# Node update of a four-layer graph network: own features in the same tile as the sums, one product of 128 rows

## The diff under test

The weights stand in one tile `w_c1` [128, 96], the half for the sums first. The column of ones of the messages comes last, so that `acc` holds the sums in rows 0 to 63 and the counts in row 64. In the node stage the count row is stored to DRAM; once that has landed, the own features are loaded in four pieces (tiles 0, 1 to 3, 4 to 7, 8 to 12) into rows 64 to 127 of `acc`, over the count row, and then the counts are loaded as [49, 128]. The hidden layer of a tile is one product of 128 rows. The ring `n0_xt` and the memset of the zero weight row are gone.

```diff
--- before.py
+++ after.py
@@ -107,8 +107,7 @@
         w_b = sb("w_b", [D, H])
         w_m2 = sb("w_m2", [H + 1, D])
         b_m1 = sb("b_m1", [H, 1])
-        w_c1x = sb("w_c1x", [D, HC])
-        w_c1a = sb("w_c1a", [D + 1, HC])
+        w_c1 = sb("w_c1", [2 * D, HC])
         b_c1 = sb("b_c1", [HC, 1])
         w_c2 = sb("w_c2", [HC + 1, D])
         w_g1 = sb("w_g1", [D, H1])
@@ -223,7 +222,7 @@
                 (w_b[:, :], P["L0_gnn_W_m1"][D:2 * D, :]),
                 (w_m2[0:H, :], P["L0_gnn_W_m2"]), (w_m2[H:H + 1, :], P["L0_gnn_b_m2"].unsqueeze(0)),
                 (b_m1[:, :], P["L0_gnn_b_m1"].unsqueeze(1)),
-                (w_c1x[:, :], P["L0_gnn_W_c1"][0:D, :]), (w_c1a[1:D + 1, :], P["L0_gnn_W_c1"][D:2 * D, :]),
+                (w_c1[0:D, :], P["L0_gnn_W_c1"][D:2 * D, :]), (w_c1[D:2 * D, :], P["L0_gnn_W_c1"][0:D, :]),
                 (b_c1[:, :], P["L0_gnn_b_c1"].unsqueeze(1)),
                 (w_c2[0:HC, :], P["L0_gnn_W_c2"]), (w_c2[HC:HC + 1, :], P["L0_gnn_b_c2"].unsqueeze(0)),
                 (w_g1[:, :], P["L1_gnn_W1"]), (b_g1[:, :], P["L1_gnn_b1"].unsqueeze(1)), (w_g2[:, :], P["L1_gnn_W2"]),
@@ -247,7 +246,7 @@
                 sp.dma_start(src_i[:, :], P["src_l"]).then_inc(s_src, 16)
                 sp.dma_start(pick_i[:, :], P["src_rows"].rearrange("(p n) e -> p (n e)", p=PICK_P)).then_inc(s_picks, 16)
                 sp.dma_start(lane_i[:, :], P["src_cols"]).then_inc(s_picks, 16)
-                sp.wait_ge(cleared, 4)
+                sp.wait_ge(cleared, 3)
                 for to, of in loads:
                     sp.dma_start(to, of).then_inc(s_load, 16)
                 past = NP + W - N - 1
@@ -302,9 +301,8 @@
             def _(dve):
                 link = linker(dve, vchain)
                 nc.vector.memset(czero[:, :], 0.0).then_inc(cleared, 1)
-                nc.vector.memset(w_c1a[0:1, :], 0.0).then_inc(cleared, 1)
                 nc.vector.memset(unit[:, :], 0.0).then_inc(cleared, 1)
-                dve.wait_ge(cleared, 3)
+                dve.wait_ge(cleared, 2)
                 nc.vector.memset(unit[0:1, :], 1.0).then_inc(cleared, 1)
                 dve.wait_ge(s_dst, 16)
                 link(nc.vector.tensor_copy(dst_f[:, :], dst_i[:, :]))
@@ -633,7 +631,7 @@
 
             @block.vector
             def _(dve):
-                nc.vector.memset(msg[:, :, :, 0:1], 1.0)
+                nc.vector.memset(msg[:, :, :, D:D + 1], 1.0)
                 nc.vector.memset(steady[:, :], 1.0)
                 nc.vector.memset(comb_t[64:ATT, :, :], 0.0)
                 nc.vector.memset(w_all[64:ATT, :, :], 0.0)
@@ -921,7 +919,7 @@
                         act.wait_ge(gen_hidden, g + 1)
                         nc.scalar.activation(hid[0:H, 0, :], ps_h[0:H, :], ACT.Gelu, bias=b_m1[:, :]).then_inc(gen_hidden_sb, 1)
                         act.wait_ge(gen_product, g + 1)
-                        nc.scalar.activation(msg[:, 0, :, 1:1 + D], ps_m[:, 0:SUB * D].rearrange("p (s f) -> p s f", s=SUB),
+                        nc.scalar.activation(msg[:, 0, :, 0:D], ps_m[:, 0:SUB * D].rearrange("p (s f) -> p s f", s=SUB),
                                              ACT.Gelu).then_inc(gen.message, 1)
                     gen.each_group(act, step)
 
@@ -962,7 +960,7 @@
                         i, k, g = slot(i, k)
                         act.wait_ge(message, done(g))
                         act.wait_ge(summed, done(g - 2))
-                        nc.scalar.activation(msg[:, k % 2, :, 1:1 + D], ps_m[:, 0:SUB * D].rearrange("p (s f) -> p s f", s=SUB),
+                        nc.scalar.activation(msg[:, k % 2, :, 0:D], ps_m[:, 0:SUB * D].rearrange("p (s f) -> p s f", s=SUB),
                                              ACT.Gelu).then_inc(message_sb, 1)
 
                     for n in range(3):
@@ -1012,13 +1010,14 @@
         with ExitStack() as c:
             sem, own = stage_semaphores(c, "n0_")
             hidden, hidden_sb, product, product_sb, centred, squared = (sem(n) for n in ("hidden", "hidden_sb", "product", "product_sb", "centred", "squared"))
-            s_xt = [sem(f"xt{k}") for k in range(2)]
+
+            PIECES = (0, 1, 4, 8, NT)
+            s_xt = [sem(f"xt{k}") for k in range(len(PIECES) - 1)]
             ones_set, chain, s_kept, s_cnt, degrees, top_lanes, top_all, reduced, rooted = (
                 sem(n) for n in ("ones_set", "chain", "kept", "cnt", "degrees", "top_lanes", "top_all", "reduced", "rooted"))
             from_dve, from_act = ([sem(f"{n}{k}") for k in range(3)] for n in ("from_dve", "from_act"))
             top = sb("n0_top", [128, 1], ctx=c)
             cnt_hi = sb("n0_cnt_hi", [HI, LANES], ctx=c)
-            xt = sb("n0_xt", [D, 2, GE], ctx=c)
             hid = sb("n0_hid", [HC + 1, 2, GE], ctx=c)
             comb = sb("n0_comb", [128, 2, SUB, D], ctx=c)
             sq = sb("n0_sq", [128, 2, SUB, D], ctx=c)
@@ -1040,14 +1039,12 @@
 
             @block.sync
             def _(sp):
-                for t, _, n in places:
-                    at_least(sp, hidden, t - 1)
-                    sp.dma_start(xt[:, t % 2, 0:n * LANES], P["x_cols"][:, t * GE:t * GE + n * LANES]).then_inc(s_xt[t % 2], 16)
-                    if t == 0:
-                        sp.dma_start(cnt_dram.unsqueeze(0), acc[0:1, 0:NP]).then_inc(s_kept, 16)
-                    if t == 1:
-                        sp.wait_ge(s_kept, 16)
-                        sp.dma_start(cnt_hi[:, :], cnt_dram.rearrange("(h p) -> h p", p=LANES)).then_inc(s_cnt, 16)
+                sp.dma_start(cnt_dram.unsqueeze(0), acc[D:D + 1, 0:NP]).then_inc(s_kept, 16)
+                sp.wait_ge(s_kept, 16)
+                for k in range(len(PIECES) - 1):
+                    cols = slice(PIECES[k] * GE, min(PIECES[k + 1] * GE, NP))
+                    sp.dma_start(acc[D:2 * D, cols], P["x_cols"][:, cols]).then_inc(s_xt[k], 16)
+                sp.dma_start(cnt_hi[:, :], cnt_dram.rearrange("(h p) -> h p", p=LANES)).then_inc(s_cnt, 16)
 
             @block.tensor
             def _(pe):
@@ -1056,9 +1053,9 @@
                 def hide(t, n):
                     at_least(pe, hidden_sb, t - 1)
                     cols = n * LANES
-                    nc.tensor.matmul(ps_h[t % 2][0:HC, 0:cols], w_c1a[:, :], acc[0:D + 1, t * GE:t * GE + cols], start=True, stop=False)
-                    pe.wait_ge(s_xt[t % 2], (t // 2 + 1) * 16)
-                    nc.tensor.matmul(ps_h[t % 2][0:HC, 0:cols], w_c1x[:, :], xt[:, t % 2, 0:cols], start=False, stop=True).then_inc(hidden, 1)
+                    if t in PIECES:
+                        pe.wait_ge(s_xt[PIECES.index(t)], 16)
+                    nc.tensor.matmul(ps_h[t % 2][0:HC, 0:cols], w_c1[:, :], acc[:, t * GE:t * GE + cols], start=True, stop=True).then_inc(hidden, 1)
 
                 def multiply(t, first, n):
                     pe.wait_ge(hidden_sb, t + 1)
```

## What the kernel has to compute

```python
h = gelu(concat([x[src], x[dst], edge_attr_32]) @ W_m1 + b_m1)
messages = gelu(h @ W_m2 + b_m2)
boxes = segment_sum(messages, dst, N)                      # [6250, 64]
c = gelu(concat([x, boxes]) @ W_c1 + b_c1)                 # W_c1 [128, 96]
combined = gelu(c @ W_c2 + b_c2)                           # W_c2 [96, 64]
x = layernorm(x + (x + combined))
# layer 1: deg = counts + 1 (self loop), y = x / sqrt(deg), then summed over the edges
```

## Baseline

| what | value |
|---|---|
| median of 3 runs | 5203.9 us (5197.91 to 5205.78) |
| the profiled execution | 5200.71 us, its span 5198.9 us |
| granted clock of the matrix engine, mean | 0.908 |
| busy share: PE, DVE, ACT, POOL | 90%, 66%, 39%, 56% |
| node stage: first and last instruction of DVE | 2065.68 and 2155.73 us |
| first product of the node stage, first product of the stage after | 2066.65 and 2166.38 us |
| products of the node stage (records, mean of one) | L1059: 24, 1094 ns; L1061: 24, 1112 ns; L1067: 98, 428 ns |
| loads of own features | 12 of 128.0 KB, 2.5 us each to landing |

### One profiled run, no edit

One profiled execution on the slowest core, in us unless ns is written; L12 is line 12 of the kernel. 1 busy time (PEld: TensorE's weight loads), 2 busy tenths in 40 slices (PEclk: granted clock), 3 DMA queues, 4 the chain that ended last, 5 costly groups with the idle time before them and its releaser, 6 DMA issues. The chain is left out here.

```text
span 5198.9 us, 131296 instructions
## 1 busy us (share of the span) xinstructions
PE 4676.6 (90%) x34377; PEld 3270.3 (63%) x34377; DVE 3423.3 (66%) x11586; ACT 2029.1 (39%) x4573; POOL 2901.2 (56%) x2940
## 2 busy tenths in 40 slices
PE   4999999999999999798978888888889888699878
PEld 2666666666666665598865555555555555499778
DVE  6788888888888885433445556555555555588844
ACT  4666666666666665211321111111111111133411
POOL 5777777777777775000017777777777777400000
PEclk9999999999999997699989999999999998755589
DMA  3333333333333332387866666666666666577378
GB/s 81 105 105 102 104 105 102 105 105 102 104 105 103 103 105 79 152 320 284 300 223 185 189 192 183 196 189 184 197 189 184 196 187 185 155 199 199 109 309 310
DMA packets 763319, 861.61 MB, mean 166 GB/s; under 512 B 494524, under 2 KB 599699, under 8 KB 738083
## 3 DMA queue, kind: packets, MB, share of 16 engines
q1 hardware_dynamic: 655494, 761.33, 45.2%
q0 software_dynamic: 93664, 96.10, 9.9%
q10 hardware_dynamic: 14078, 3.21, 0.3%
HBM read 583.78 MB, written 276.48 MB: 165 GB/s over the span
## 5 line engine op out<-in xcount | busy, mean ns | idle before, releaser
L188 POOL DMA_INDIRECT e_rows<-tab_t,e_idx x1411 | 1371.3, 972 | 1041.7 <-DMA e_idx<-in_src_l 611.9
L188 POOL DMA_INDIRECT l_comb<-in_x_rows,l_idx x1516 | 1525.9, 1007 | 486.2 <-issue 460.4
L1744 PE MATMUL e_g<-y,e_hot_rows 128*128 128x448 bf16 x4221 | 973.1, 384 | 198.6 <-DVE e_hot_rows L1802 198.1
L1744 PEld LDWEIGHTS e_g<-y,e_hot_rows 128*128 128x128 bf16 x4221 | 415.6, 104 | 601.4 <-issue 324.9
L1769 ACT ACTIVATE e_sq<-e_h 128x256 f32<-128x256 f32 x403 | 168.0, 417 | 1478.4 <-DVE e_h L1832 1472.3
L1832 DVE TENSOR_TENSOR e_h<-e_p,e_rows 128x256 f32<-128x256 f32 x403 | 171.1, 425 | 705.1 <-DMA e_rows<-tab_t,e_idx 638.4
L943 ACT CAST l_chunk_counts<-l_ps_c 128x784 bf16<-128x784 f32 x403 | 327.2, 812 | 624.2 <-PE l_ps_c L816 593.9
L1721 PEld LDWEIGHTS e_p<-w_e1e,e_att 64*128 64x128 f32 x3224 | 400.8, 192 | 209.8 <-issue 209.8
L664 DVE TENSOR_SCALAR l_hot_key<-l_iota_k,keys 128x392 bf16<-128x392 f16 x1612 | 524.7, 326 | 0.0
L1721 PE MATMUL e_p<-w_e1e,e_att 64*128 64x64 f32 x3224 | 454.9, 283 | 46.6 <-DVE e_h L1832 23.7
L1247 PE MATMUL gs_ps<-y,gs_blocks 128*128 128x192 bf16 x4802 | 424.9, 250 | 41.6 <-DMA gs_blocks<-counts 40.6
(11 more groups left out here) (284 smaller groups left out, 6724.3 us busy)
## 6 DMA issues: line engine op xcount, KB each, us to landing
gs_blocks<-counts SPq DMA_DIRECT2D x98, 1568.0 KB, 8.1
counts<-l_win_counts SPq DMA_DIRECT2D x403, 294.0 KB
e_blk<-counts SPq DMA_DIRECT2D x49, 1568.0 KB
turned_counts<-e_turned_b SPq DMA_DIRECT2D x49, 1568.0 KB
r_blocks<-turned_counts SPq DMA_DIRECT2D x49, 1568.0 KB, 8.3
h_edges<-e_h SPq DMA_DIRECT2D x403, 176.0 KB
e_h<-h_edges SPq DMA_DIRECT2D x201, 352.0 KB, 3.5
e_att<-in_att_t SPq DMA_DIRECT2D x403, 128.0 KB
```

The lines of the kernel that those rows point to most:

```text
L188: nc.gpsimd.indirect_dma_start(out=to[:, k, s, 0:D], out_offset=None, in_=tab, in_offset=bass.IndirectOffsetOnAxis(ap=idx[:, at:at + 1], a ...
L1744: last = nc.tensor.matmul(ps_g[m % 2][:, 0:STEP * D].rearrange("p (b f) -> p b f", f=D), hot_rows[:, m % 2, a, :], y3[0][:, a * STEP:(a + ...
```

## Forecast, written ahead of the run

The prediction took the matrix engine at 1.2 GHz as the limit where the change acts. A 4.7 us start wait less 19.5 us of removed products gave -15 us, hence 5189 us, between 5175 and 5197.

## Measured

The edit hardly moved the run time (-0.2%).

| what | before | after |
|---|---|---|
| median of 22 runs each | 5203.9 us (5195.18 to 5215.16) | 5194.28 us (5179.81 to 5210.34) |
| ratio, 95% interval | | 0.998 [0.9972, 0.9988] |
| span of the profiled execution | 5198.9 us | 5195.9 us |
| node stage, first to last DVE instruction | 2065.68 to 2155.73: 90.05 us | 2067.82 to 2141.34: 73.52 us |
| the rest of the span | 5108.8 us | 5122.4 us |

The kernel is 9.6 us faster by the medians; the interval is 6 to 15 us. The node stage alone is 16.5 us shorter in the traces.

A forecast was written before the change was run, and what follows sets the result against it.

The forecast's parts named there:

- the matrix engine bounds nine tiles, and the vector engine the part behind them: Node stage: matrix engine busy 20.00 of 20.00 us; after nine tiles, vector engine busy 11.95 of 14.00 us, length kept.
- a 128-row product costs what a 64-row one does: Node stage, hidden layer: the merged product costs what one of the two replaced does, as columns streamed stay the same.
- Ten turns of 1.95 us, 19.5 us removed: Node stage, ahead of its second part: ten hidden products fall away at 1.95 us each, 19.5 us removed.
- A wait of 4.7 us at the start: Node stage start: count row stored before own features load, so the first product starts near 2071, about 4.7 us lost.
- the other pieces and the counts land without a wait: Node stage, first two tiles: remaining feature pieces and reloaded counts should land while these are multiplied; nothing added.
- The sum for the stage, 15 us gained: Node stage: 4.7 us lost at the start less 19.5 us of removed products, -15 us.
- the new order of the messages worth nothing: Messages, with the column of ones last: the new column order was worth nothing that could be seen.
- The slow rival: Node stage: counts reloaded behind 1.5 MB at 55 GB/s hold the matrix engine some 18 us more, 5207 us; no separate chance.
- The fast rival: Node stage, first part: a 128-row product might bring 2.4 GHz, about 15 us more gained, 5174 us; chance 1 in 8.

## Looking back

### Why the prediction was right in the node stage, and too large for the whole kernel

The main cause of the measured outcome is the turn of the matrix engine that fell away. In the first part of the node stage the matrix engine is the limit. It ran without a pause at a granted clock of 0.50 (1.2 GHz), and merging the 65-row and the 64-row product into one of 128 rows took a tile from 5.61 to 3.36 us. With two products put back, both reading the shared tile, and the loads in four pieces, the wait for them at the start and the new order of the messages left as changed, a tile took 5.61 us, the node stage 93.65 instead of 73.52 us, and the kernel 5211.48 us beside 5204.32 for the kernel before. The new order of the messages alone left the node stage at 90.07 us against 90.05.

Point by point:

- That the matrix engine bounds nine tiles, and the vector engine the part behind them: right. The second part took 33.26 us before and 33.27 after.
- That a 128-row product costs what a 64-row one does: right, and a little less, 1.76 us for its turn at 0.50 against 1.95. The Trainium skill says in "TensorE: Matmul & The Clock Gate", section "Why this matters for your kernels", that a product over 32 rows takes the same time as one over 128. The traces agree for the rows at hand: a product of 512 columns is 1.97 us long with 128 rows, and 1.97 and 2.02 us with 65 and 64.
- Ten turns of 1.95 us, 19.5 us removed: the sum was close, its parts were not. A tile lost 2.25 us, as the two turns that stay also shortened, by 0.14 and 0.16 us. Ten of these are 22.5 us; 2.07 us went to waits for the second piece of the loads and for the counts, and the first two tiles saved 2.0 us each and not 2.25. From the first product to the second part the stage became 19.98 us shorter.
- A wait of 4.7 us at the start for the store of the counts and the first load: the first product starts 3.44 us later in the stage than before. The term was too large by 1.3 us: the store takes 2.01 us when it goes first, not the 2.9 us read where a load stood ahead of it, and it is issued 0.29 us ahead of the stage's first DVE instruction, not 0.29 us behind it. That the other pieces and the counts land without a wait was wrong, by 0.68 and 1.39 us.
- The sum for the stage, 15 us gained, measured 16.5. That it came so close is in part luck: the tiles gave about 2.5 us more than said and the start cost 1.3 us less, and the 2.07 us of waits that the sum had at nothing took most of that back.
- The kernel as a whole gained 9.6 us (interval 6 to 15); its 5194.28 us lie inside the predicted range (5175 to 5197) and 5.3 us above the predicted 5189. That is 0.18% (interval 0.12 to 0.28), so what came was a change within 0.2%, which had been given a chance of 0.19, and not one beyond it, which had been given 0.75. The step that missed is that all the rest stays as it is, with the new order of the messages worth nothing: outside the node stage the traces read 5108.8 us before and 5122.4 and 5110.2 us in two traces of the changed kernel. So most of what two traces differ by there is wander between executions; but 22 runs of each kernel leave about 7 us between the stage's gain and the medians, and that is more than the interval allows if the rest were unchanged. With the new order alone the kernel measured 1.0008 of before, with 0.9998 to 1.0018 for its interval, which would fit 7 us and would fit nothing. Taking the stage's change from that of the medians leaves the rest 4.3 us longer with the new order alone, 6.9 in the changed kernel, 5.0 with the store and loads moved ahead of the stage, 3.6 with two products put back and 7.2 with dummy products, and 1.0 us shorter with the product issued twice. All six have the new order, and the first of them has the weights apart as before, so a small loss that comes with the order is the likelier reading, but no interval here shows it. The other candidate, the addresses of everything that is allocated behind the merged weights, was not tried. This part stays open.
- The slow rival, that the counts arrive late behind the 1.5 MB of loads and hold the matrix engine for 18 us: wrong, the wait was 1.39 us. The DMA engines moved 229 GB/s from 2072.5 to 2075 us, right behind the issues, not 55.
- The fast rival, that the 128-row product brings the upper clock, given 1 in 8: it did not come in the two traces of the changed kernel, but the stage was near it. With the product issued twice the clock came to 1.00 and the stage took 67.12 us in spite of the extra work; with the store and loads moved ahead of the stage, so that products follow one another from the start, it came to 1.00 before the second layer of the first tile, and the stage took 54.53 us. The clock's part of that was about 13.5 us (19.0 us less the 5.5 us of the later start and the two waits), and 15 had been put on it.

That the engine was busy did not by itself bring the upper clock here. The Trainium skill says in "TensorE: Matmul & The Clock Gate", section "What's actually happening", that activity releases the throttle. Read as busy time this does not hold in this kernel. A window of before, with products of 65, 64 and 97 rows, and one of after (columns: stretch, length, busy PE PEld DVE ACT POOL, clock, DMA share, GB/s):

```profile
2075.00:2124.00 49.00, 49.00 (x107) 22.13 (x107) 15.96 (x47) 13.09 (x28) 0.38 (x1) 0.50 0.09 25
```

```profile
2080.00:2112.00 32.00, 32.00 (x93) 20.95 (x93) 16.96 (x50) 12.99 (x28) 0.38 (x1) 0.50 0.00 1
```

In both the engine was busy for the whole stretch and was granted 0.50. Two kernels come close to a pair that differs in rows: both idle for about 10.1 us ahead of the first product and then do two products of 512 columns per tile. With 128 rows in each, the second overwriting the first, the clock came to 1.00 by the third product, 3.5 us behind the start of the first; with 65 and 64 rows that add up in one bank it was 0.50 from 2070 to 2130 us, with the engine busy for 60.00 of 60.00 us. A single 128-row product per tile came to 1.00 when the first two stood side by side without a wait, and stayed at 0.50 when waits of 0.68 and 1.39 us lay between the first tiles; no run separated these two waits from the idle time ahead of them (6.59 us where the clock came, 10.03 where it did not; the kernel before idled for 6.59 us too and stayed at 0.50). With 20 dummy products ahead of the first one the clock was 1.00 for the first tile and 0.50 behind a wait of 2.98 us for the counts.

### What to carry to other kernels

Price a removed product by the turn it holds at the clock of that stage, and then ask what the engine does in the first microseconds of the stage: here the waits that came from loading over a row that must first be stored cost 5.5 us themselves, and with them gone the clock gave some 13.5 us more, against the 22.5 us of ten shorter tiles. Moving the store and the loads under the end of the stage before won both; filling the first wait with dummy products won nothing here, as the wait for the counts behind it was left. And where a change is worth 0.3% of a long program, read the stage in the trace for the cause and the many runs for the size, since the other stages of the changed kernel moved by 12 us between two executions.

### What the runs showed of the hardware that was not expected

- Issuing a 128x512 fp32 product twice per tile made the stage shorter, 67.12 against 73.52 us: the granted clock went from 0.50 to 1.00 and a product from about 2 us to about 1 us.
- A matrix engine that was busy for 49.00 of 49.00 us, with products of 64 to 97 rows, stayed at a granted clock of 0.50.
- In one trace a stage that had started at 1.00 was at 0.50 behind a wait of 2.98 us, and the tiles after it, with the engine always busy (15.00 of 15.00 us), did not bring it back. In another a wait of 1.33 us at the same place left it at 1.00.
- The same mix of one 128-row product and one second layer per tile ran at 1.00 for 10.00 us where the clock had come up (a tile in 1.73 us), and at 0.50 for 32.00 us where it had not (3.36 us).
- With one product in place of two that accumulate, the turns that stay are 0.14 and 0.16 us shorter at 0.50; with two put back they are 1.90 and 1.76 us again. No run shows why.
